# Six stages on one core: tiles of x and residual kept over all stages, loads for the next stage issued in the running one

### What does this kernel compute?

```python
x = x + attention(layernorm(x))                     # 32 heads of 32, 8 key heads, causal, rope
x = x + window_attention(layernorm(x), ctx)         # 8 heads, window of 16, projections with biases
x = x + lora_mixture(layernorm(x))                  # 64 experts of rank 16, best 16 per token
x = x + sparse_mlp(layernorm(x))                    # silu gate, the smaller half of the gates set to 0
x = x + autocorrelation(layernorm(x), ctx, ctx)     # FFT correlation, best 9 lags, gathered values
x = x + routed_linear(layernorm(x))                 # dense 1024x1024 plus 8 experts of rank 16, sparsemax
```

### Which lines change?

`xn`, `xr` and the identity belong to a `Carry` that lives over all stages. At its end a stage loads the next stage's first two tiles of x (already stored) into `xn`; its last stores count on a semaphore that SP awaits in the next stage, before `xr` is loaded. The window stage's constants are loaded and made in the attention stage, the mixture's down weights in the window stage, the routed weights in the autocorrelation stage, on GpSimd in place of VectorE. In the mixture, GpSimd makes its second block sums before the residual, and SP stores the sums before the residual and loads the next blocks at a step's end. The autocorrelation loads its first matrix and the first context tile first. Clears of the longer-lived semaphores are added after the mixture and at the end.

```diff
+class Carry:
+    def __init__(self, sb, sem):
+        self.xn = sb("xn", [P, 2, D])
+        self.xr = sb("xr", [P, 2, D])
+        self.ident = sb("ident", [P, P])
+        self.ahead = [sem(f"ahead{p}") for p in range(2)]
+        self.stored = sem("stored")
+        self.stage = 0
+    def load_ahead(self, sp, norm, x_out):
+        for p in range(2):
+            sp.wait_ge(norm.landed[p].free, 16 * (PAIRS + 1))
+            sp.dma_start(self.xn[:, p, :], rows(x_out, 0, p)).then_inc(self.ahead[p], 16)
+    def stores_landed(self, sp):
+        if self.stage > 0:
+            sp.wait_ge(self.stored, 2 * 16 * self.stage)
+    def store_done(self, x_tile, it, p):
+        return self.stored if isinstance(it, int) and it == PAIRS - 1 else x_tile[p].free
...
     def load_one(self, sp, it, p):
+        if is_first(it) and self.carry.stage > 0:
+            sp.wait_ge(self.carry.ahead[p], 16 * self.carry.stage)
+            sp.nop().then_inc(self.landed[p].full, 16)
+            return
...
 # at the end of a stage's SP program (window attention shown)
                 each_batch(sp, step)
+                carry.load_ahead(sp, norm, x_out)
                 store(PAIRS - 1, 1)
-                for p in range(2):
-                    sp.wait_ge(x_tile[p].free, 16 * (PAIRS + 1))
...
+class StrassenWeights:
...
+    def make(self, nc, pool):
+        w = [self.w[:, i, :, :] for i in range(7)]
+        for loaded in self.loaded:
+            pool.wait_ge(loaded, 16)
+        nc.gpsimd.tensor_tensor(w[MT1], w[MB12], w[MB11], ALU.subtract)
+        pool.drain()
+        nc.gpsimd.tensor_tensor(w[MT2], w[MB22], w[MT1], ALU.subtract)
+        nc.gpsimd.tensor_tensor(w[MT3], w[MB22], w[MB12], ALU.subtract)
+        pool.drain()
+        return nc.gpsimd.tensor_tensor(w[MT4], w[MB21], w[MT2], ALU.subtract)
...
 # lora_mixture, SP
+                load_blocks(0)
+                carry.stores_landed(sp)
+                open_slots(sp, x_tile)
                 def body(j, left):
                     if left == 2:
                         norm.load(sp, j + 2)
-                    if not is_first(j):
-                        sp.wait_ge(sums_stored, 64 * j)
-                    for n in range(2):
-                        sp.dma_start(blocks[:, n, :, :], ...).then_inc(blocks_full, 16)
+                    elif left == 0:
+                        carry.load_ahead(sp, norm, x_out)
...
-                    for p in (1, 0):
-                        sp.wait_ge(y_ready[p], 2 * (j + 1))
-                        sp.dma_start(rows(x_out, j, p), xr[:, p, :]).then_inc(x_tile[p].free, 16)
                     for t, (n, k) in enumerate(((0, 0), (1, 1), (1, 0), (0, 1))):
                         sp.wait_ge(sums_made, 4 * j + (1, 3, 2, 4)[t])
                         sp.dma_start(w_sums[...], blocks[:, n, k, :]).then_inc(sums_stored, 16)
+                    for p in (1, 0):
+                        sp.wait_ge(y_ready[p], 2 * (j + 1))
+                        sp.dma_start(rows(x_out, j, p), xr[:, p, :]).then_inc(carry.store_done(x_tile, j, p), 16)
+                    sp.wait_ge(sums_stored, 64 * (j + 1))
+                    if left:
+                        load_blocks(j + 1)
                 each_step_two_ahead(sp, body)
-                sp.wait_ge(sums_stored, 64 * PAIRS)
...
 # lora_mixture, GpSimd
                     block_sums(j, True)
                     if left == 2:
                         x_sums(j + 2)
+                    block_sums(j, False)
                     residual(j)
                     if left:
                         h_sums(j + 1)
-                    block_sums(j, False)
...
 # autocorrelation, SP
-                sp.dma_start(mats[:, :, :], dft).then_inc(loaded, 16)
-                sp.dma_start(ident[:, :], eye).then_inc(loaded, 16)
+                sp.dma_start(mats[:, 0:1, :], dft[:, 0:1, :]).then_inc(loaded, 16)
...
+                load_kv(0, 0)
                 for p in range(2):
                     norm.load_one(sp, 0, p)
-                    load_kv(0, p)
+                sp.dma_start(mats[:, 1:, :], dft[:, 1:, :]).then_inc(mats_loaded, 16)
+                load_kv(0, 1)
...
                 cross_keys(0)
+                routed.load(sp)
...
 # autocorrelation, GpSimd
                 powers(0)
-                with pool.Fori(0, PAIRS - 1) as it:
+                powers(1)
+                routed.make(nc, pool)
+                with pool.Fori(1, PAIRS - 1) as it:
                     powers(it + 1)
...
 # routed_linear, VectorE: the four subtractions on wb and their waits are gone
                 norm.vector(v, 0)
                 v.wait_ge(made, 2 + ROUTED)
...
                 route(0)
```

More of the change, by code:

```diff
@@ L287, in self_attention @@
         cs = sb("cs", [P, 2, HD])
-        ident = sb("ident", [P, P])
+        ident = carry.ident
         mask = sb("mask", [P, P])
@@ L291, in self_attention @@
         mask16 = sb("mask16", [P, P], BF16)
-        norm = Norm(nc, sb, sem, slots, x_in)
-        xr = sb("xr", [P, 2, D])
+        norm = Norm(nc, sb, sem, slots, x_in, carry)
+        xr = carry.xr
         xT = sb("xT", [P, 2, DC, P])
@@ L366, in _ @@
                 load_columns(sp, wo, w_o, columns(D), wo_loaded)
+                consts.load(sp)
                 open_slots(sp, x_tile)
@@ L370, in store @@
                     sp.wait_ge(y_ready[p], it + 1)
-                    sp.dma_start(rows(x_out, it, p), xr[:, p, :]).then_inc(x_tile[p].free, 16)
+                    sp.dma_start(rows(x_out, it, p), xr[:, p, :]).then_inc(carry.store_done(x_tile, it, p), 16)
                 def step(b, it, p, last):
@@ L395, in _ @@
                 norm.pool(pool, 0)
-                with pool.Fori(0, PAIRS - 1) as it:
+                norm.pool(pool, 1)
+                consts.make(nc, pool, ident)
+                with pool.Fori(1, PAIRS - 1) as it:
                     norm.pool(pool, it + 1)
@@ L691, with __init__, load, make @@
 OUT, SUM = 6, 7
-def window_attention(nc, x_in, x_out, ctx_in, w_x, b_x, parity, v_row, band, eye):
+class WindowConstants:
+    def __init__(self, sb, sem, sources):
+        self.sources = sources
+        self.w = sb("w", [P, 4, P])
+        self.bias = sb("bias", [P, 4])
+        self.par = sb("par", [P, 4])
+        self.vrow = sb("vrow", [1, P + 2 * NK])
+        self.mask = sb("mask", [P, NK])
+        self.mask16 = sb("mask16", [P, NK], BF16)
+        self.ident16 = sb("ident16", [P, P], BF16)
+        self.qbias = sb("qbias", [P, 2])
+        self.wo = sb("wo", [P, 2, P])
+        self.loaded = sem("w_loaded")
+    def load(self, sp):
+        for out, source in zip((self.w[:, :, :], self.bias[:, :], self.par[:, :], self.vrow[:, :], self.mask[:, :]),
+                               self.sources):
+            sp.dma_start(out, source).then_inc(self.loaded, 16)
+    def make(self, nc, pool, ident):
+        pool.wait_ge(self.loaded, 16 * 5)
+        pool.tensor_copy(self.ident16[:, :], ident[:, :])
+        pool.drain()
+        pool.tensor_copy(self.mask16[:, :], self.mask[:, :])
+        pool.drain()
+        for e in range(2):
+            pool.tensor_scalar(self.qbias[:, e:e + 1], self.par[:, e:e + 1], self.bias[:, 0:1], None, ALU.mult)
+            pool.drain()
+            pool.tensor_scalar(self.wo[:, e, :], self.w[:, 3, :], self.par[:, 2 + e:3 + e], None, ALU.mult)
+            pool.drain()
+def window_attention(nc, carry, consts, mix, x_in, x_out, ctx_in):
     with ExitStack() as ctx:
@@ L700, in window_attention @@
         PS = ctx.enter_context(nc.psum_tensor("w_ps", [P, 8, BANK], F32))
[L701 to L704, removed]
+        w, bias, par, qbias, wo, vrow = consts.w, consts.bias, consts.par, consts.qbias, consts.wo, consts.vrow
+        ident, ident16, mask16 = carry.ident, consts.ident16, consts.mask16
         ybias = sb("ybias", [P, 1])
[L706 to L711, removed]
         ones = sb("ones", [P, QUAD])
-        norm = Norm(nc, sb, sem, slots, x_in)
-        xr = sb("xr", [P, 2, D])
+        norm = Norm(nc, sb, sem, slots, x_in, carry)
+        xr = carry.xr
         cpad = sb("cpad", [P, 2, PADDED])
@@ L723, in window_attention @@
         o = sb("o", [P, 2, BLOCKS, 2, NQ])
-        loaded = sem("loaded")
         made = sem("made")
@@ L777, in project_at @@
             return at((name,) if it is None else (p, name), it, last)
-        LOADS = 16 * 6
-        MADE = 12
+        MADE = 6
         with nc.Block() as block:
@@ L785, in _ @@
             def _(sp):
[L786 to L790, removed]
-                sp.dma_start(ident[:, :], eye).then_inc(loaded, 16)
-                sp.dma_start(mask[:, :], band).then_inc(loaded, 16)
-                sp.dma_start(vrow[:, :], v_row).then_inc(loaded, 16)
+                open_slots(sp, c_tile + norm.landed)
                 def load_ctx(it, p):
@@ L799, in _ @@
                 load_ctx(0, 0)
-                norm.load_one(sp, 0, 1)
+                for p in range(2):
+                    norm.load_one(sp, 0, p)
```

(169 more changed lines are left out.)

49 lines of the change are left out of this document (8 added, 41 removed).

### What does the profiler show before the change?

How to read it: one execution, slowest core, us unless ns; L and a number is a source line. 1 busy time by engine, 2 the same in 40 slices (tenths; PEclk the granted TensorE clock), 3 DMA queues, 4 the chain that set the end, 5 groups by cost and what they waited for, 6 DMA issues and landing times. The chain is left out here.

```text
span 4548.4 us, 59910 instructions
## 1 busy us (share of the span) xinstructions
PE 4156.4 (91%) x19282; PEld 2354.1 (52%) x19282; DVE 2781.9 (61%) x6243; ACT 1845.4 (41%) x3531; POOL 577.0 (13%) x500
## 2 busy tenths in 40 slices
PE   8999998998997999789688999999999997999799
PEld 4555554666664555356354555555656553444354
DVE  4555553666664544248688786868787823888532
ACT  3343333555553111026475564646464701333100
POOL 0000000000001555510001010101010010000244
PEclk9999999999997999989898999999999998999899
DMA  3010101111113333488276777686959563444331
GB/s 136 29 42 28 35 30 41 48 57 57 57 48 115 121 155 154 170 295 277 86 240 206 246 248 264 221 284 204 307 186 315 179 220 103 150 138 139 117 110 66
DMA packets 167972, 673.49 MB, mean 148 GB/s; under 512 B 19889, under 2 KB 21810, under 8 KB 165682
## 3 DMA queue, kind: packets, MB, share of 16 engines
q1 hardware_dynamic: 167730, 670.36, 43.0%
HBM read 572.24 MB, written 72.88 MB: 142 GB/s over the span
## 5 line engine op out<-in xcount | busy, mean ns | idle before, releaser
L2272 PE MATMUL g_ps<-g_ring,g_xT 128*128 128x344 f32 x3584 | 1062.3, 458 | 72.3 <-ACT g_u L2161 25.3
L2272 PEld LDWEIGHTS g_ps<-g_ring,g_xT 128*128 128x128 f32 x3584 | 685.3, 192 | 441.0 <-issue 26.4
L2346 PE MATMUL g_ps<-g_ring,g_sT 128*128 128x512 f32 (+1 forms) x1408 | 610.7, 593 | 1.9 <-ACTq L2192 1.0
L2179 ACT ACTIVATE g_spare_act<-g_high,g_small 128x1504 bf16<-128x1504 uint16 x256 | 394.3, 1541 | 241.3 <-DVE g_small L1972 187.4
L2179 ACT ACTIVATE g_spare_act<-g_low,g_small 128x1504 bf16<-128x1504 uint16 x256 | 394.2, 1541 | 132.1 <-DVE g_small L1972 123.0
L2346 PEld LDWEIGHTS g_ps<-g_ring,g_sT 128*128 128x128 f32 (+1 forms) x1408 | 265.0, 190 | 335.2 <-issue 330.6
L1945 DVE TENSOR_SCALAR_CACHE_REDUCE g_spare<-g_low,g_small 128x1248 uint16<-128x1248 uint16 x256 | 376.8, 1510 | 16.0 <-issue 7.4
L1945 DVE TENSOR_SCALAR_CACHE_REDUCE g_spare<-g_high,g_small 128x1248 uint16<-128x1248 uint16 x256 | 376.5, 1508 | 2.9 <-issue 0.2
L593 PE MATMUL a_ps<-a_wqkv,a_xT 128*128 128x512 f32 x768 | 338.2, 594 | 0.0
L529 ACT ACTIVATE a_probs<-a_ps,a_nmax 128x128 f32<-128x128 f32 x512 | 180.8, 365 | 215.6 <-DVE a_nmax L438 207.4
L2004 DVE TENSOR_TENSOR g_u<-g_u,g_ps 128x344 f32<-128x344 f32 x276 | 138.6, 510 | 206.9 <-PE g_ps L2272 184.9
(11 more groups left out here) (284 smaller groups left out, 5776.6 us busy)
## 6 DMA issues: line engine op xcount, KB each, us to landing
g_ring<-w_sums SPq DMA_DIRECT2D x256, 688.0 KB, 5.0
g_ring<-in_w_gu SPq DMA_DIRECT2D x192, 688.0 KB, 5.1
g_ring<-in_w_down SPq DMA_DIRECT2D x160, 512.0 KB, 3.3
m_blocks<-in_w_gu SPq DMA_DIRECT2D x16, 1376.0 KB, 8.3
w_sums<-m_blocks SPq DMA_DIRECT2D x32, 688.0 KB, 3.7
c_vf<-c_vf SPq DMA_DIRECT2D x64, 256.0 KB, 3.8
a_xn<-in_x SPq DMA_DIRECT2D x16, 512.0 KB, 3.9
a_xr<-in_x SPq DMA_DIRECT2D x16, 512.0 KB, 3.6
```

What stands on the lines that cost most here:

```text
L2179: nc.scalar.activation(spare_act[:, p, :], keys[:, p, DVE_COLS:I], ACT.Sign, scale=-1.0, bias=trial[:, p:p + 1], accum_out=signs[:, p:p + 1])
L2272: last = nc.tensor.matmul(PS[:, bank, 0:WIDE], xT[:, half, a, c, :], ring[:, slot, c * WIDE:(c + 1) * WIDE], start=(c == 0), stop=(c == HC ...
L2346: last = nc.tensor.matmul(PS[:, 2 * p + own, :], sT[0:q, p, c, :], ring[0:q, slot, h * BANK:(h + 1) * BANK], start=(c == 0), stop=(c == le ...
```

### How long did it take before?

| what | value |
|---|---|
| time, median of 3 | 4550.12 us (4546.94 to 4551.95) |
| profiled execution, own time | 4550.19 us |
| its span | 4548.4 us |
| TensorE matmul busy (PE) | 4156.4 us, 91% of the span |
| VectorE busy (DVE) | 2781.9 us, 61% |
| ScalarE busy (ACT) | 1845.4 us, 41% |
| GpSimd busy (POOL) | 577.0 us, 13% |
| a 512 KB tile of x (`a_xn`), issue to landing | 3.9 us, median |

### What did the forecast say?

TensorE was taken to set the time inside the stages (busy 91%), with the change acting at the hand-overs. Gains of 28 + 24 + 5.6 less 5 us of costs made 53 us, so 4497 us, between 4478 and 4519.

### What happened to the run time?

Change in run time: -1.2%.

| | before | after |
|---|---|---|
| time, median | 4548.81 us (4546.94 to 4551.95, 4 runs) | 4498.84 us (4485.48 to 4499.15, 4 runs) |
| ratio, 95% interval | | 0.9884 (0.9871 to 0.9896) |
| profiled execution, own time and span | 4550.19, 4548.4 us | 4485.48, 4483.6 us |

The change takes off 50.0 us, 1.2%. The profiled execution after is the fastest of its four by 13 us; the first experiment gives a second trace of the same kernel, at 4498.6 us.

The account below looks back on a forecast made before the run.

Parts of the forecast that it names:

- Four ordinary hand-overs, 28 us: Hand-overs into the mixture and routed stages save 6.5 us each, into the autocorrelation 7, into the window stage 8: 28 us.
- two round trips of 3.9 us: At each hand-over the awaited last store and the first load leave the chain, 3.9 us each from issue to landing.
- the first context tile being loaded ahead of the large matrix load: Into the autocorrelation: the first context load goes ahead of the large matrix load, within that hand-over's 7 us.
- The long hand-over into the sparse stage, 24 us: Mixture into sparse stage: next stage starts 20 us sooner, first statistics need not wait 4.55 us for x: 24 us.
- GpSimd should end some 2 us after VectorE: End of the mixture: with blocks loaded and stored a step earlier, GpSimd ends some 2 us after VectorE.
- The wait for h, 5.6 us: Routed stage: weight differences leave VectorE, routing comes earlier, and TensorE's 5.6 us wait for h goes.
- Costs, 5 us: 5.8 MB of weights ahead of the autocorrelation's small exchanges cost perhaps 3 us, three more clears with barriers about 2 us.
- The way to the other side: Early weights delay first window and autocorrelation tiles 30 us each, sums delay eight mixture steps 1.3 us each: about 4564 us; slower 0.02.

Follow-up runs that it names:

- the first experiment: The changed kernel run again with no edit, for a second trace: 4501.21 us, ratio 0.9898 to the kernel before.

### Why was the prediction right, and where its terms were off?

The forecast was 4497 us, between 4478 and 4519; measured were 4498.84 us, 50.0 us less than before. The main cause is the one it named: TensorE stood still for less time at the five hand-overs between stages, some 52 us in all against 100 before. (This and what follows is read from a second trace of the changed kernel, 4498.6 us long, near the median; the trace of its fastest execution is 4483.6 us long.) Three parts of the change account for the gain, as far as the times can tell. Undone singly, the mixture's new order was worth 15.8 us, the kept tiles (first x loaded ahead, last stores not awaited) 25.6 us, and the routed weights made a stage earlier 6.9 us, the last with times that overlap those of the changed kernel. That is 48.3 us in sum, against 47.6 us in all on the chip where these ran; with the three undone together the ratio to the kernel before was 1.0002 (0.999 to 1.0014).

That the sum came within 3 us is partly luck: two of its gains were put too high, one too low, and a cost of about the expected size lay elsewhere.

- *Four ordinary hand-overs, 28 us.* TensorE's waits there fell by 7.3 us into the window stage (15.06 + 0.95 us before, 5.42 + 3.28 after), 6.1 into the mixture, 7.2 into the autocorrelation and 5.7 into the routed stage, 26.3 us. The term was near; its reason, two round trips of 3.9 us, was a little large. With both put back, a store awaited cost 2.3 us (6.5 against 4.2 us from its issue to the next stage's start), and a first x that had to be loaded came 3.4 us after the stage's start instead of 0.15. That the store is the cheaper fits the profile after, where these stores land in 2.9 us, median, and the loads of x in 5.0 us. The Trainium skill, "DMA: Bandwidth & Descriptors", section "Anatomy of one DMA", puts down about 2 us of a transfer that GpSimd issues to fixed cost, most of it waiting until the last byte is confirmed. The stores here are issued by SyncE and landed in 2.9 us as a whole; no run here splits that. At one hand-over the size was right for another reason: into the autocorrelation the kept tiles were worth 3.0 us and not 6.5, and with all three parts undone the wait was still 12.2 us instead of 16.3. The other 4.1 us then come from the rest of the change, most likely from the first context tile being loaded ahead of the large matrix load, which was put at 0.5 us; no run undoes that alone.
- *The long hand-over into the sparse stage, 24 us.* The wait fell from 36.0 to 14.5 us, by 21.5. That the order of the mixture's block sums and transfers made it long is shown: with the old order put back, and x still loaded ahead, GpSimd ended 19.0 us after VectorE and the wait was 31.5 us, 17.0 us more. With the new order kept but each stage awaiting its stores and loading x itself, it was 20.0 us, 5.5 us more. The step that was mis-sized is "GpSimd should end some 2 us after VectorE": it ended 4.9 us after (1895.2 and 1890.2 us in the trace of the fastest execution). The blocks, issued at 1865.2 us, came only at 1876.4 us, and from then on GpSimd worked almost without a pause.
- *The wait for h, 5.6 us.* It was gone, or 0.7 us in the trace of the fastest execution, and came back at 5.6 us with the routed weights combined on VectorE again. The routed stage as a whole was then 9.1 us longer by single traces, so this term was small; 2.4 us of the 9.1 are TensorE's busy time.
- *Costs, 5 us: 3 us for weights loaded in the autocorrelation, 2 us for clears.* The size fits, the make-up does not. Loading and combining the weights cost the autocorrelation 1.5 us (444.1 against 442.6 us for the stage, single traces). From the end of the last store's issue to the end of the span it took 6.4 us before and 7.2 after, so the two clears there cost 0.7 us. What the prediction did not have is what GpSimd's subtractions on weights do to VectorE instructions beside them. In the window stage two VectorE instructions took 8.07 us instead of 2.36, and TensorE waited 5.6 us more for what they make; this is in both traces of the changed kernel, and no run removes it. In the mixture, instructions of 0.23 us (one) and 0.42 us (two together) took 3.46 and 8.54 us and TensorE waited 4.1 us, in the second trace but not in that of the fastest execution. With the mixture's subtractions put later those instructions were short again and the 4.1 us wait fell to two of 1.8 us in sum, yet the time stayed at 4501.15 us. The Trainium skill, "SBUF — State Buffer", section "Who interferes with whom", says that some VectorE instructions and GpSimd's take one pair of ports in turn, each for its whole length; the trace agrees, as each of the three in the mixture is delayed by 3 to 4 us beside GpSimd instructions of 4.5 us.
- *The way to the other side.* It feared that the mixture's new order would delay its steps by 1.3 us each. With the old order put back the stage was 17.0 us longer, as much as its hand-over, so the steps themselves took the same time. It also feared 30 us at the first tiles of the window and autocorrelation stages from the weights loaded ahead; the cost was 5.6 us in the window stage, by GpSimd's work and not by the transfers, and 1.5 us in the autocorrelation.

The fastest run, 4485.5 us, is not a better hand-over. Against the trace at 4498.6 us its waits at the hand-overs are the same within 0.2 us and TensorE's idle time within 0.7 us; the same matmuls took 15.7 us less, at a mean granted clock of 0.972 against 0.968.

### What carries over to other kernels?

Where stages follow one another, list the one long wait of the main engine at each hand-over and ask what ends last in it: an awaited store, a first load, or a helper engine's leftover work. The first two go by loading the next stage's first tile from rows long stored and awaiting the last stores later, 25.6 us at five hand-overs here. The third stayed with that alone (31.5 us of wait) and went by reordering the helper's work and its transfers, which was worth 15.8 us at a single one. Work moved to another engine is to be checked for what runs beside it there: here GpSimd's subtractions made two VectorE instructions take 8.07 us instead of 2.36.

### What did the runs show of the hardware?

After the same wait of 9.64 us at the start of the mixture, the same 32 small matmuls took 3.79 us in one trace and 7.09 us in another of the same program. The granted clock during them tells them apart: 0.50, which is 1.2 GHz, from 1440 to 1450 us in the trace at 4498.6 us, and 1.00, 2.4 GHz, from 1437 us on in the trace at 4483.6 us. Before them TensorE had in both traces waited 7.62 us, done eight matmuls, waited 9.64 us and transposed most of the first tile at 0.50. The eight matmuls took 5.35 us at a mean granted clock of 0.69 in the slower trace, and 6.51 us at 0.56 in the faster. So the length of a pause alone did not fix what the next matmuls cost, and differences of a few us in one trace say little.
